# First row maximum one routed block later, the answer tiles laid under the tile for x, exp's table loaded ahead of attention

**Trace summary.** The page is one execution under the profiler, slowest core; times in us unless marked ns, Lnnn a source line. Parts: engine busy times, 40 slices in busy tenths (PEclk is TensorE's granted clock), DMA queues, the critical chain, the costliest instruction groups (busy, mean ns, idle before and its releaser), DMA issues.

```text
span 1195.8 us, 17687 instructions
## 1 busy us (share of the span) xinstructions
PE 1151.4 (96%) x6212; PEld 696.4 (58%) x6212; DVE 832.6 (70%) x1562; ACT 753.3 (63%) x1393; POOL 393.0 (33%) x436
## 2 busy tenths in 40 slices
PE   5999999799989999999999999999999999999996
PEld 4666679799965545555555555555555555545542
DVE  6723243255538888887888888788888878888870
ACT  5454455444546666766666667666666676766676
POOL 0166653300025371441506153251515234142000
PEclk9799999899999999999999999999999999999998
DMA  9011145554431202021120202112020202112000
GB/s 339 10 52 45 45 128 158 139 151 144 147 88 43 79 6 59 15 77 36 39 61 5 58 15 76 29 44 62 8 58 15 76 11 58 46 28 56 4 7 5
DMA packets 73864, 75.32 MB, mean 63 GB/s; under 512 B 25248, under 2 KB 58912, under 8 KB 73264
## 3 DMA queue, kind: packets, MB, share of 16 engines
q1 hardware_dynamic: 69680, 65.80, 20.0%
q0 software_dynamic: 4096, 8.40, 2.4%
HBM read 30.06 MB, written 18.35 MB: 40 GB/s over the span
## 4 chain that ended last, share of the span: by engine, by line
PE 63%; DVE 6%; issue 1%; ACT 0%; POOLq 0%; POOL 0%; DVEq 0%; ACTq 0%
PE ps L1431 22%; PE ps L1443 20%; PE ps L1088 18%; DVE neg_half L1155 4%; PE ps L1109 1%; DVE acc L1502 1%; PE ps L1117 1%; PE ps L1114 0%; DVE pre L1184 0%; PE ps L1102 0%; ACT prob L1471 0%; DVE pv_sb L1507 0%; DVE attn L1198 0%; DVE r_sum L1193 0%; ACT L1471 0%
## 5 line engine op out<-in xcount | busy, mean ns | idle before, releaser
L1155 DVE TENSOR_REDUCE neg_half<-ps 128x1 f32<-128x512 f32 x1024 | 647.2, 684 | 178.4 <-PE ps L1088 168.6
L1471 ACT ACTIVATE prob<-ps 128x512 f32<-128x512 f32 x1024 | 545.1, 598 | 210.9 <-PE ps L1431 190.6
L1431 PE MATMUL ps<-q_raw,k_mask 128*128 128x512 f32 x1024 | 431.4, 426 | 4.4 <-ACTq L1464 3.9
L1088 PE MATMUL ps<-k_raw,q_mask 128*128 128x512 f32 x1024 | 412.9, 403 | 9.1 <-DMA q_mask<-raw 6.3
L1431 PEld LDWEIGHTS ps<-q_raw,k_mask 128*128 128x128 f32 x1024 | 191.7, 188 | 231.8 <-ACT prob L1471 160.8
L1443 PE MATMUL ps<-prob,v_st 128*32 128x512 f32 x2048 | 272.7, 604 | 2.5 <-issue 1.2
L1088 PEld LDWEIGHTS ps<-k_raw,q_mask 128*128 128x128 f32 x1024 | 193.6, 189 | 50.7 <-DVE neg_half L1155 14.6
L629 ACT ACTIVATE hidden<-ps,w 128x512 f32<-128x512 f32 x92 | 62.9, 688 | 83.9 <-PE ps L513 77.5
L1385 POOL TENSOR_TENSOR result<-attn,acc 128x256 f32<-128x256 f32 x16 | 11.8, 736 | 294.6 <-DVE attn L1198 158.0
L534 PEld LDWEIGHTS ps<-w,hidden 128*128 128x128 f32 x736 | 95.4, 193 | 6.2
L534 PE MATMUL ps<-w,hidden 128*128 128x128 f32 x736 | 97.5, 276 | 0.0
(11 more groups left out here) (152 smaller groups left out, 1018.4 us busy)
## 6 DMA issues: line engine op xcount, KB each, us to landing
w<-in_w SPq DMA_DIRECT2D x23, 322.0 KB, 4.0
k_mask<-k_raw SPq DMA_DIRECT2D x64, 96.0 KB
slots<-zero SPq DMA_DIRECT2D x4, 1472.0 KB, 11.6
w_raw<-in_w SPq DMA_DIRECT2D x23, 256.0 KB, 2.9
x_tok<-slots SPq DMA_DIRECT2D x23, 256.0 KB, 3.3
answers<-y_tok SPq DMA_DIRECT2D x23, 256.0 KB, 2.3
k_raw<-raw SPq DMA_DIRECT2D x16, 256.0 KB
q_mask<-raw SPq DMA_DIRECT2D x64, 64.0 KB
```

The costliest lines, as they stand in the source:

```text
L1088: nc.tensor.matmul(max_bank(par, k, lone_bank)[:, :], q_mask[par][:, j, qt * P:(qt + 1) * P], k_raw[par][:, kh * CH:(kh + 1) * CH], start= ...
L1155: nc.vector.tensor_reduce(out=neg_half[par][:, qt, j, kh:kh + 1], in_=max_bank(par, k, lone_bank)[:, :], axis=AX.X, op=ALU.max, negate=True)\
L1431: nc.tensor.matmul(score_bank(n, par, s)[:, :], k_mask[par][:, j, kt * P:(kt + 1) * P], q_raw[par][:, qh * CH:(qh + 1) * CH], start=True, ...
L1471: nc.scalar.activation(prob[s // J % 2][:, j, :], score_bank(n, par, s)[:, :], ACT.Exp, scale=SCALE)\
```

**Timings so far.**

- median of 3 runs: 1197.69 us (1197.49 to 1198.04)
- the profiled execution: 1197.96 us, its span 1195.8 us
- busy in the span: TensorE 96%, VectorE 70%, ScalarE 63%, GpSimd 33%
- routed blocks: from about 160 us to 345.1 us
- attention's first matmul: 349.03 us
- TensorE's mean granted clock: 0.983 of 2.4 GHz

**Task.**

```python
xn = _layernorm(x)
qkv = (xn @ w_qkv.T + b_qkv)                      # 16 heads of 8
q, k = rope(elu(q) + 1), rope(elu(k) + 1)
s = softmax(q @ k.T / sqrt(8)) @ v + lepe          # lepe: 3-tap convolution of v along the tokens
h_s = sum of 2 shared experts(rmsnorm(xn) * g_shared)
h_r = sum over the top 2 of 8 routed experts, weighted by sigmoid scores
out = x + s * silu(xn + h_s + h_r)
# an expert: gelu(xn @ W1 + b1) @ W2 + b2, 128 -> 512 -> 128
```

**Change tried.** Three edits. `FIRST_MAX` goes from 9 to 10, so each of the 45 maxima, and the rounds counted with them, stands one routed block later. The two tiles `y_tok` become halves of attention's tile `x_b`, which is now allocated ahead of the first stages; their store semaphores become attention's, and the wait for the last stores moves from the end of `experts` to where attention first writes `x_b` (SyncE) and first gathers from `answers` (GpSimd). Last, ScalarE runs an exp over one column at the end of `experts`, which loads exp's table there.

```diff
@@ experts
-        y_tok = [sb(f"y_tok{i}", [P, CT, C]) for i in range(SPARE)]
+        y_tok = ffn["y_tok"]
+        warm = sb("warm", [P, 1])
-        y_st = [sem(f"f_y_st{i}") for i in range(SPARE)]
+        y_st = ffn["y_st"]
+        warm_ok = sem("f_warm_ok")
@@ experts, sync
                 ahead.sync(sp, k)
-            for i in range(SPARE):
-                sp.wait_ge(y_st[i], 16 * ((ROUTED + SPARE - 1 - i) // SPARE))
@@ experts, scalar, after the last step
+            nc.scalar.activation(warm[:, :], ffn["gain_r"][:, :], ACT.Exp).then_inc(warm_ok, 1)
+            act.wait_ge(warm_ok, 1)
@@ attention
+        x_b = sb("x_b", [P, KT, C])
+        answer_st = [sem(f"a_answer_st{i}") for i in range(2)]
-        FIRST_MAX = 9
+        FIRST_MAX = 10
...
-        x_b = sb("x_b", [P, KT, C])
+        def answers_stored(eng):
+            for i in range(2):
+                eng.wait_ge(answer_st[i], 16 * ((ROUTED + 1 - i) // 2))
@@ attention, sync
+            answers_stored(sp)
             sp.dma_start(x_b[:, :, :], x_v[0, :, :, :]).then_inc(x_b_in, 16)
@@ attention, gpsimd, item 0
                 if n == 0:
+                    answers_stored(pool)
                     gather(0, 0, KT * TOPK)
@@ build
+            ffn["y_tok"] = [tiles["x_b"][:, i * CT:(i + 1) * CT, :] for i in range(2)]
+            ffn["y_st"] = tiles["answer_st"]
```

More of the change, by code:

```diff
@@ L1282, in attention @@
         tiles = {"k_mask": k_mask[0], "q_mask": q_mask[0], "stage": stage, "rope": rope, "feat": feat, "pre": pre,
-                 "v_st": v_st}
+                 "v_st": v_st, "x_b": x_b, "answer_st": answer_st}
         first_stages(Ahead, tiles)
```

**Forecast.** TensorE, busy 96% of the span, was taken as the bound. Gains of 5.1 + 1.8 + 1.7 = 8.6 us took the profiled 1197.96 us to 1189.4, or 1189.1 us against the median; range 1185.3 to 1192.6.

**Effect.** The kernel now needs 0.5% less time.

The changed kernel takes **1191.14 us** in the median (1190.90 to 1192.38), the kernel before 1197.49 (1197.17 to 1198.04): a ratio of 0.995, 95% interval 0.9939 to 0.9960. The prediction was 1189.1 us, with 1185.3 to 1192.6 as its range. The profiled execution of the change is its longest, 1192.38 us with a span of 1190.2; the other four have spans of 1188.8 to 1189.2.

A forecast was written before the change was run, and what follows sets the result against it.

The forecast's parts named there:

- the sum of 8.6 us: Whole kernel: gains of 5.1 us in blocks 10 and 11, 1.8 us from the stores and 1.7 us from the table.
- The new wait for the tokens, and block 10: TensorE waits 2.6 us for block 11's tokens until 238.55, then 1.1 us for a chain; block 11 starts at 244.95.
- Block 11, "0.5 us more": Block 11's weight lands 3.3 us after (11, 0), where it was 2.8 before, costing TensorE 0.5 us more.
- what follows up to the weight of block 11 took 7.77 us: SyncE's issues from block 8's store to block 11's weight take 7.77 us as before, so that weight is issued at 244.1.
- The first loss of 9.3 us, 3.0 of it the clock: Blocks 9 and 10 lost 9.3 us: 6.28 waiting for q_mask rows, 3.0 at half clock; 5.1 us is gained back.
- The stores under x_b, 1.8 us: At attention's start SyncE no longer holds the barrier for the last store, so the first score comes 1.8 us sooner.
- The table, 1.7 us, if the clock stays: Loading exp's table before the barrier brings attention's first product with the values 1.7 us closer, nothing if the clock falls.
- the clock falls again: Rival: half clock after the idle times in block 10 and ahead of attention, 1190.6 to 1193.8 us, chance 0.2.
- A clock of 0.5 in block 10: A sign that would show the prediction wrong: TensorE's granted clock at half in block 10.
- the first term: Gain in blocks 10 and 11 from moving the first maximum one block later: 5.1 us.
- the third term: Gain at attention's start from loading exp's table at the end of the experts: 1.7 us if the clock is kept.
- The rule weighed in the prediction: A table switch adds a drain of about 1380 ns to its 1283 ns load, which would make the gain 0.3 us smaller.

The follow-up runs named there:

- E0: The changed kernel itself, unaltered, measured and profiled once more: 1191.51 us.
- E4: The changed kernel with SyncE's four k_mask moves issued two steps later, behind block 11's loads: 1189.42 us.
- E2: The kernel before with only the tiles of outgoing answers laid under attention's x tile and their store wait moved: 1196.11 us.
- E3: The kernel before with only the one-column exp on ScalarE at the end of the experts: 1197.72 us.
- E1: The kernel before with only the first row maximum one routed block later: 1193.98 us.
- E11: The kernel of E5 without the exp at the experts' end, so the table load is back behind attention's first score: 1185.91 us.
- E9: The changed kernel with six unused repeats of the first product of (10, 1), filling TensorE's wait for block 11's tokens: 1191.85 us.
- E5: The changed kernel with the k_raw moves and half of the q_mask moves issued two steps earlier, the other half one step earlier: 1185.50 us.
- E6: The kernel of E5 with the first maximum back in block 9: 1185.55 us.
- E7: The changed kernel with four unused matmuls at the end of the experts, filling TensorE's idle time at the barrier: 1190.70 us.
- E10: The changed kernel with the added matmuls of both E7 and E9: 1190.68 us.

**Why the prediction was right, and where it was off.**

The direction, the mechanism and the range held; the sum of 8.6 us was too large against a median gain of 6.35. By its steps:

- *The new wait for the tokens, and block 10.* Predicted: transposes at 238.55, block 11 at 244.95. Measured: 239.07 and 245.61; this execution reached block 8 0.49 us later (the second product of (8, 0) at 220.59, 220.10 before), so 238.58 and 245.12. Right.
- *Block 11, "0.5 us more".* Measured: 1.45 in the first profile, 0.81 in E0. The step that failed is "what follows up to the weight of block 11 took 7.77 us": it took 245.97 − 236.81 = 9.16, because the first `k_mask` move, with three loads now issued shortly ahead of it, takes 1.33 us longer to issue. The price was taken from a place without those loads. E4 shows that these moves hold block 11 back; why the first of them takes longer stays open.
- *The first loss of 9.3 us, 3.0 of it the clock.* That is one execution's value. (The means of 0.70 and 0.68 put the fall at 230.4 and the return at 240.6, not at 230.6 and 240.4; the 3.0 us stand.) In E2 and E3, with that place unchanged, the clock takes about 1 us less, so the first part is worth 3.9 us against the profile of before (A + B less the 1.9 of B that belong to the barrier) and 2.9 against theirs. 5.1 was predicted.
- *The stores under x_b, 1.8 us.* Measured 1.89 (B of before and E2) and 1.94 (E1 and the change). Right as a shift of the first score. Alone it did not reach the end in the profiled execution, because C took it back.
- *The table, 1.7 us, if the clock stays.* C shrinks by 1.62 in E0, where it stays, and by 0.35 in the first profile, where it falls. The condition was named, and it holds in some executions and not in others. Of the 1.62 us, 0.95 are the load (E11), the rest is the clock.
- *The rival "the clock falls again".* It came in part: both profiles of the change show one fall, at different places. A clock of 0.5 in block 10, which the prediction named as a sign of being wrong, is there in E0. Its price for block 10 (1.5 to 3 us) was wrong: no cost shows there, since the chain behind the weight takes as long (E0, E9). The Trainium skill, TensorE: Matmul & The Clock Gate, Part 1, has the monitor's window run free of the kernel's work; the two profiles of one kernel agree with that.

The sums close: 3.9 + 1.9 + 0.35 = 6.15 us in the first profile, 4.2 + 1.9 + 1.62 = 7.7 in E0. Against the predicted 8.6 the first profile lacks 1.2 in the first term and 1.35 in the third; E0 lacks 0.9 in the first alone. The median gain stays below E0's: outside the stretches E0's execution took 0.86 us more than that of before (0.56 ahead of them, 0.30 behind them), and the profiled execution of before lay 0.5 us above the median of its runs. That executions of the change which lose the clock at the barrier hold the median down as well is argued, not shown; how many do was not counted, since only a profile places a fall. In the profiles with about 2 us of idle time there and no table load behind it, the clock stayed in four (E0, E5, E6, E9) and fell in two (the first of the change, and E4): whether the third term is had in full was chance, as far as these show.

The rule weighed in the prediction, the drain with a table load (the Trainium skill, ScalarE: Activation LUTs, What ACT_TABLE_LOAD costs), does not show. The gelu before the load ends at about 339.71, the load starts at 339.72 and ends at 341.00, and the exp starts at 341.02: no 1.38 us lie there, and the sum without the drain was the right one.

**What to carry to other kernels.**

When a consumer waits for rows, look first at what the producer's queue issues ahead of whom: moving the consumer one block later got 3.9 of the 9.3 us back, moving the producer's issues earlier got 9.1 (A + B of before and E5, less the 1.9 of the barrier). A queue's issue time is no constant (the same move took 0.86 us and 2.19); price it behind the transfers that will stand ahead of it. And a part that shortens a wait can be worth less alone than with the other stall behind that wait removed: the profile of E2 gave 1.79 of its 1.89 us back behind the first score, though three parts that gave 4.6 us singly and 6.35 together do not show it by their medians.

**What was not expected of the hardware.**

- The same idle time has both outcomes for the clock. After 2.39, 2.18 and 2.24 us in block 10 it stayed (the change, E1, E7), after 2.30 and 2.27 it fell (E0, E4); after 2.06 us at the barrier it fell once (the change) and stayed three times (E0, E5, E6).
- Where the clock fell at the barrier it was back at 347.8 in the change (from 344.4 on), and in E1 only at 350.1 (from 343.3 on), though TensorE was fully busy there from 346.
- The same four moves of `k_mask` took SyncE 3.15 or 3.16 us to issue in eight traces and 4.07 to 4.48 in the six with three loads shortly ahead of them (the change, E0, E1, E7, E9, E10). Only the first differs: 0.85 or 0.86 us, and 1.78 to 2.19. The mean DMA share over the issue does not tell them apart: 0.87 to 0.90 in each of the seven traces read for it (before, the change, E0, E1, E2, E4, E5).
